# Cross attention and a routed FFN on one core: the first batch alone through the front, shared products between the gates

### What does this kernel compute?

```python
def _fp8_quant_dequant(x):                       # one scale for the whole tensor
    amax = jnp.max(jnp.abs(x))
    scale = 448.0 / jnp.maximum(amax, 1e-12)
    q = jnp.clip(x * scale, -448.0, 448.0).astype(jnp.float8_e4m3fn)
    return q.astype(jnp.float32) / scale

def _L0_xattn_ref(input, weight, bias):
    return jnp.einsum('bmk,bkn->bmn', _fp8_quant_dequant(input), _fp8_quant_dequant(weight)) + bias

def _L0_ffn_ref(x, gate_w, w1, w2, w3, sw1, sw2, sw3):
    def _swiglu(t, wa, wb, wo):
        return (jax.nn.silu(t @ wa.T) * (t @ wb.T)) @ wo.T
    t = x.reshape(-1, 256)
    scores = jax.nn.softmax(t @ gate_w.T, axis=-1)
    weights, indices = jax.lax.top_k(scores, 2)
    y = jnp.zeros_like(t)
    for e in range(16):
        w_e = jnp.sum(jnp.where(indices == e, weights, 0.0), axis=-1)
        y = y + _swiglu(t, w1[e], w3[e], w2[e]) * w_e[:, None]
    return (y + _swiglu(t, sw1, sw3, sw2)).reshape(x.shape)

x = x + _L0_xattn_ref(_layernorm(x), ctx_2048, mask_Bx1xS2_ff0)
x = x + _L0_ffn_ref(_layernorm(x), gate_w, w1, w2, w3, sw1, sw2, sw3)
```

### What was edited?

SyncE loads the gate and shared weights before it waits for the blanks. ScalarE and VectorE take batch 0 through scaling and rounding before batch 1; the last batch comes later. TensorE does the first shared product behind the gate of batch 0, and two more behind that of batch 1, ahead of the attention of batches 2 and 3. ScalarE rounds the up weights in the order 0 to 15, where it began with expert 8, and the last batch's LN stands ahead of all of them. GpSimd places the first rows before the LN scale of batch 2. In the loop VectorE makes the low parts of weights at the end of a step.

```diff
+HI_UPS = tuple(range(E))
...
+            sp.dma_start(gate[:, :, :].rearrange("p c e -> p (c e)"), gate_in).then_inc(gate_loaded, 16)
+            sp.dma_start(sw[:, :], sw_in).then_inc(sw_loaded, 16)
             sp.wait_ge(blank_made, 1)
             sp.dma_start(blank_rows, blank.unsqueeze(1).broadcast_to(list(blank_rows.shape))).then_inc(blanked, 16)
-            sp.dma_start(gate[:, :, :].rearrange("p c e -> p (c e)"), gate_in).then_inc(gate_loaded, 16)
-            sp.dma_start(sw[:, :], sw_in).then_inc(sw_loaded, 16)
...
             root(2)
+            add_mask(0)
             root(3)
-            for b in range(B):
+            for b in range(1, B):
                 add_mask(b)
...
             root(B + 1)
+            pool.wait_ge(blanked, 16)
+            pool.wait_ge(slots_made, 1)
+            place(0, 0)
+            place(0, 1)
             root(B + 2)
-            pool.wait_ge(blanked, 16)
-            place_batch(0)
+            place(1, 0)
             root(B + 3)
+            place(1, 1)
...
             scale_ctx(0)
-            scale_ctx(1)
             act.wait_ge(x_scale_made, 1)
             act.wait_ge(yT_done, NT)
             scale_x(0)
+            scale_ctx(1)
             scale_x(1)
             scale_ctx(2)
             scale_x(2)
-            scale_ctx(3)
-            scale_x(3)
             normalise(B)
             keep_xT(0)
             keep_xT(1)
+            scale_x(3)
+            scale_ctx(3)
             normalise(B + 1)
+            shared_silu(0)
             keep_xT(2)
             keep_xT(3)
-            down_hi(0)
+            down_hi(0, 1)
             normalise(B + 2)
-            down_hi(1, 2)
-            shared_silu(0)
-            down_hi(3)
+            shared_silu(1)
+            shared_silu(2)
             keep_xT(4)
             keep_xT(5)
-            down_hi(4, 5)
-            up_hi(8)
-            shared_silu(1)
+            down_hi(2)
             normalise(B + 3)
-            up_hi(9)
-            shared_silu(2)
+            down_hi(3)
+            shared_silu(3)
             keep_xT(6)
             keep_xT(7)
-            up_hi(10, 11)
-            shared_silu(3)
+            down_hi(4, 5)
+            up_hi(0, 1)
             act.wait_ge(chosen_made, B)
             a.activation(logits, logits_ps, ACT.Copy).then_inc(logits_kept, 1)
             down_hi(6, 7)
-            up_hi(12, 13, 14)
+            up_hi(2, 3)
             shared_silu(4)
-            up_hi(15, 0)
+            up_hi(4, 5, 6)
...
-            up_hi(5, 6, 7)
+            up_hi(12, 13, 14, 15)
...
-                dve.wait_ge(hi_up_made, UPS.index(e) + 1)
+                dve.wait_ge(hi_up_made, HI_UPS.index(e) + 1)
...
             round_ctx(0)
-            round_ctx(1)
             round_x(0)
             v.tensor_tensor(dequant, dq_x, dq_c, ALU.mult)
-            round_x(1)
+            round_ctx(1)
             attend(0)
             attended_moments(0)
+            round_x(1)
             round_ctx(2)
-            round_x(2)
             attend(1)
             attended_moments(1)
             choose(0)
+            round_x(2)
+            slots(0)
+            round_ctx(3)
             attend(2)
             attended_moments(2)
-            slots(0)
-            round_ctx(3)
+            shared_mul(0)
             round_x(3)
             choose(1)
+            shared_mul(1)
             attend(3)
             attended_moments(3)
+            shared_mul(2)
             slots(1)
-            shared_mul(0)
             choose(2)
-            shared_mul(1)
             slots(2)
+            shared_mul(3)
             down_lo(0)
-            shared_mul(2)
+            add_z(0)
             choose(3)
...
-                for _ in range(LO_AT.get(s, 0)):
-                    part, e = next(later)
-                    (up_lo if part == "up" else down_lo)(e)
                 if exists(s + 1):
                     ...
                 if exists(s):
                     dve.wait_ge(hT_hi_made, s + 1)
                     v.tensor_tensor(hT_lo[:, s % 2, :], hT_ps[:, 0:D], hT_hi[:, s % 2, :].bitcast(F32),
                                     ALU.subtract).then_inc(hT_split, 1)
+                for _ in range(LO_AT.get(s, 0)):
+                    part, e = next(later)
+                    (up_lo if part == "up" else down_lo)(e)
...
-                if s == 2:
+                if s == 1:
                     destinations(0, slice(0, E))
...
             gate_logits(0)
             gate_logits(1)
-            attention(2)
+            shared_up(0)
             prefix(0)
             turn_t(2)
             turn_t(3)
+            attention(2)
             gate_logits(2)
             gate_logits(3)
-            shared_up(0)
+            shared_up(1)
+            shared_up(2)
             attention(3)
-            prefix(1)
             turn_t(4)
             turn_t(5)
+            prefix(1)
             gate_logits(4)
             gate_logits(5)
-            shared_up(1)
-            prefix(2)
-            shared_up(2)
+            shared_up(3)
+            shared_down(0)
             turn_t(6)
             turn_t(7)
+            prefix(2)
             gate_logits(6)
             gate_logits(7)
-            shared_up(3)
             prefix(3)
-            shared_down(0)
             shared_up(4)
             shared_up(5)
```

More of the change, by code:

```diff
@@ L455, in _ @@
             down_hi(6, 7)
-            up_hi(12, 13, 14)
+            up_hi(2, 3)
             shared_silu(4)
-            up_hi(15, 0)
+            up_hi(4, 5, 6)
             shared_silu(5)
-            up_hi(1, 2)
+            up_hi(7, 8, 9)
             shared_silu(6)
             down_hi(8, 9, 10)
-            up_hi(3)
+            up_hi(10)
             shared_silu(7)
             down_hi(11)
-            up_hi(4)
+            up_hi(11)
             shared_silu(8)
-            up_hi(5, 6, 7)
+            up_hi(12, 13, 14, 15)
             def step(s):
@@ L736, in _ @@
             slots(3)
[L737 to L740, removed]
+            down_lo(2, 3, 4)
             shared_mul(4)
```

### Where does the old version spend its time?

One profiled execution on the slowest core, in us unless ns is written; L12 is line 12 of the kernel. 1 busy time (PEld: TensorE's weight loads), 2 busy tenths in 40 slices (PEclk: granted clock), 3 DMA queues, 4 the chain that ended last, 5 costly groups with the idle time before them and its releaser, 6 DMA issues.

```text
span 164.3 us, 2762 instructions
## 1 busy us (share of the span) xinstructions
PE 125.3 (76%) x737; PEld 102.4 (62%) x737; DVE 112.3 (68%) x319; ACT 94.9 (58%) x261; POOL 87.3 (53%) x119
## 2 busy tenths in 40 slices
PE   0255051999934999988899999998999999987720
PEld 0124021676723788857567788887999999966510
DVE  1888999798705358986989687778656555423594
ACT  3363992457518287858586555655776666657000
POOL 6799204247773527058785787667444444462000
PEclk9999999999997599999999999999999999999995
DMA  4899999999999962341223345632343320000973
GB/s 165 255 412 370 233 262 274 287 384 397 407 395 404 402 248 72 101 50 34 64 65 96 96 129 126 175 96 83 115 120 92 76 79 1 4 0 8 355 277 128
DMA packets 21359, 30.14 MB, mean 183 GB/s; under 512 B 7288, under 2 KB 15676, under 8 KB 21216
## 3 DMA queue, kind: packets, MB, share of 16 engines
q1 hardware_dynamic: 17328, 24.68, 45.6%
q0 software_dynamic: 4016, 5.29, 12.1%
HBM read 20.43 MB, written 13.33 MB: 206 GB/s over the span
## 4 chain that ended last, share of the span: by engine, by line
PE 33%; SPq 22%; DVE 16%; DMA 13%; issue 7%; ACT 5%; POOL 1%; DVEq 0%; POOLq 0%; ACTq 0%
SPq L238 12%; PE bank L998 9%; DMA hi_raw<-weights_dram 8%; SPq L239 6%; DVE w_lo L586 5%; PE bank L869 4%; DMA lo_raw<-y_pairs 4%; PE bank L882 3%; PE bank L987 3%; PE bank L1011 3%; PE bank L976 3%; DVE x L685 2%; DVE q_ctx L779 2%; ACT xT L477 2%; ACT w_hi L371 1%
## 5 line engine op out<-in xcount | busy, mean ns | idle before, releaser
L325 POOL DMA_INDIRECT y_pairs<-mx,ints x31 | 33.0, 1064 | 23.9 <-ACT mx L499 16.2
L869 PE MATMUL bank<-r,sw 128*128 128x256 f32 (+1 forms) x96 | 26.5, 428 | 1.2 <-DVE h_plain L600 1.2
L998 PE MATMUL bank<-w_hi,xT 128*128 (+1 forms) x92 | 24.0, 342 | 0.6 <-DVE w_lo L586 0.6
L307 POOL DMA_INDIRECT x_slots<-r x16 | 16.8, 1048 | 10.9 <-DVE r L631 6.5
L319 POOL DMA_INDIRECT x_slots<-r,ints x14 | 17.2, 1231 | 9.8 <-DVE r L658 5.9
L869 PEld LDWEIGHTS bank<-r,sw 128*128 128x128 f32 (+1 forms) x96 | 19.0, 205 | 5.5 <-DVE h_plain L600 2.0
L767 DVE TENSOR_TENSOR xT<-bank,xT 128x256 fp32r<-128x256 f32 x23 | 9.8, 425 | 11.0 <-ACT xT L477 11.0
L371 ACT ACTIVATE w_hi<-lo_raw 128x704 fp32r<-128x704 f32 x16 | 11.9, 781 | 6.9 <-DMA hi_raw<-weights_dram 6.7
L779 DVE TENSOR_TENSOR q_ctx<-q_ctx,bank 128x176 f32<-128x176 f32 x31 | 10.4, 336 | 7.8 <-ACT q_ctx L484 7.8
L484 ACT ACTIVATE q_ctx<-bank 128x176 f32<-128x176 f32 x31 | 9.8, 318 | 10.2 <-PE bank L998 7.3
L493 ACT ACTIVATE q_ctx<-q_ctx 128x48 f32<-128x48 f32 x31 | 7.5, 243 | 13.7 <-DVE q_ctx L779 11.3
(11 more groups left out here) (139 smaller groups left out, 327.9 us busy)
## 6 DMA issues: line engine op xcount, KB each, us to landing
lo_raw<-weights_dram SPq DMA_DIRECT2D x16, 480.0 KB, 12.3
x_slots<-lo_raw SPq DMA_DIRECT2D x1, 4144.0 KB, 21.2
xg<-x_slots SPq DMA_DIRECT2D x31, 128.0 KB, 2.1
hi_raw<-weights_dram SPq DMA_DIRECT2D x16, 128.0 KB, 12.7
lo_raw<-y_pairs SPq DMA_DIRECT2D x4, 512.0 KB, 5.2
sw<-shared_dram SPq DMA_DIRECT2D x1, 1088.0 KB, 23.7
x<-x_dram SPq DMA_DIRECT2D x4, 256.0 KB, 3.1
r<-context_dram SPq DMA_DIRECT2D x2, 512.0 KB, 6.7
```

The lines of the kernel that those rows point to most:

```text
L307: pool.indirect_dma_start(x_slots, bass.IndirectOffsetOnAxis(ap=pos[:, i, k:k + 1], axis=0), r1[:, i, :], None, bounds_check=MAXT * P - 1, ...
L325: pool.indirect_dma_start(y_dram, bass.IndirectOffsetOnAxis(ap=dest_of[:, j:j + 1], axis=0), yo[:, j % YSLOT, :], None, bounds_check=TOPK ...
L869: last = mm(up_ps[n % 2][0:m, part * S:(part + 1) * S], sw[:, w0:w0 + m], xT_all[:, b, c, :], start=(c == 0), stop=(c == DC - 1))
L998: last = mm(to, half[:, n % 2, c * P:(c + 1) * P], wt[:, bass.ds(e * row + c * UP, UP)], start=(q == 0), stop=(q == 3 * DC - 1))
```

### How fast was the old version?

| What | Value |
|---|---|
| Time, median of 3 runs | 165.97 us (165.43 to 166.09) |
| Profiled execution, its time and its span | 166.02 us, 164.3 us |
| Busy share of the span | TensorE 76%, VectorE 68%, ScalarE 58%, GpSimd 53% |
| TensorE clock granted over the span (mean) | 0.967 |
| Slices of 4.1 us with a granted clock under 0.9, the last slice aside | the 13th (0.7) and the 14th (0.5) |
| DMA engines busy | nine tenths or more in the 3rd to the 14th slice |
| Chain that ended last, by engine | TensorE 33%, DMA queue of SyncE 22%, VectorE 16%, DMA 13% |
| Most waiting of VectorE and ScalarE for each other, in the front | shared SwiGLU multiply for its silu, 10.3 us |

### Faster or slower?

Change in run time: -5.3%.

The changed kernel takes 156.87 us (median of 4 runs, 156.51 to 157.29) against 165.70 us before (4 runs, 165.38 to 166.09): a ratio of 0.9467 with a 95% interval of 0.9429 to 0.9505, 8.8 us less. Medians here count all runs while ratios leave out disturbed ones, so a median can lie above what its ratio gives.

A forecast was written before the change was run, and what follows sets the result against it. The order of work on ScalarE and TensorE ahead of the expert loop, not its amount, sets the time there. Front 5.37 + 1.8 - 1.5 = 5.7 us plus loop 2.3 us takes 8.0 us off 165.97 us: 158.0 us (154.5 to 162.0).

The forecast's parts named there:

- The wait of 5.37 us goes, and the slow product behind it loses 1.8 us: Ahead of the expert loop: ScalarE's 5.37 us wait for expert 8's weights goes; TensorE's shared product falls from 3.76 to 1.97 us.
- The slow product speeds up in the whole change too: On TensorE ahead of the loop: the shared product after the pause, 3.76 us instead of 1.97 us, should lose 1.8 us.
- The second and third batches lose 1.5 us behind the shared products: Ahead of the loop: batches 2 and 3 each stand behind a shared product of 1.97 to 3.76 us; 1.5 us lost.
- Three shared products in TensorE's pauses help: On TensorE ahead of the loop: the change gives its pauses three shared products; no separate size given.
- The loop gains 2.3 us by the order inside a step: Expert loop: the 0.88 us subtraction moves behind work the next product awaits; some seven steps gain 0.33 us each, 2.3 us.
- The strongest way to a slower kernel, three early products at 3.76 us each: Ahead of the loop: they delay batches 2 and 3 by 11.3 us, about 9 given back: 168 us; slower had chance 0.04.

### Why was the prediction right, and where its steps were not?

The forecast was 158.0 us (154.5 to 162.0) for a kernel that takes 156.87 us; of the 165.97 us that it started from it took off 8.0 us, and 165.70 - 156.87 = 8.8 us was measured.

The main cause is one order in ScalarE's list. Before, it rounded the up weights from expert 8 on while the weights arrive from expert 0 on, waited 5.37 us for those of expert 8, and had the last batch's LN behind that wait. With only the rounding order changed to 0 to 15, and nothing else, the kernel took 158.86 us against 165.87 us (ratio 0.9598, 0.9542 to 0.9654): 7.0 us of the 8.8 us. This order is enough for the gain. The change also moves the LN ahead of all rounding of up weights, and whether that alone would do as much was not tried.

Point by point:

- *The wait of 5.37 us goes, and the slow product behind it loses 1.8 us.* The forecast put them at 7.2 us together, and the mechanism was right. With the rounding order alone the last LN started 4.70 us earlier (49.45 to 44.75 us), the last gate took 1.06 us in place of 1.89 us, the shared product behind it 1.97 us in place of 3.76 us, and the first expert product came 77.34 - 70.11 = 7.23 us earlier. That the sum met the forecast is in part luck: the LN gained 0.67 us less than the wait, and the faster gate, which the forecast did not count, gave 0.80 us. The LN stood behind the wait because ScalarE works through its list in order: the LN's scale was ready at 43.49 us, and the LN still started only behind the rounding, at 49.45 us. The Trainium skill ("TensorE: Matmul & The Clock Gate", section "Architectural detail: the array is 16× 32×32, not 1× 128×128") says that the queues of ScalarE and VectorE are strictly first in, first out. The trace agrees for ScalarE with these two times.
- *The slow product speeds up in the whole change too.* Here the step failed as it was put. The change opened another pause of TensorE, of 2.58 us, before the last batch's slots are counted, and behind it two products took 5.98 us where they take 3.62 us with the rounding order alone. The granted clock fell there again: 0.50, the lower level of 1.2 GHz, from 51 to 54 us, and 0.8, 0.5 and 0.7 in the three slices around it. The Trainium skill ("TensorE: Matmul & The Clock Gate", "Part 1: The HAM clock gate (the "warmup" mystery)", section "What's actually happening") says that TensorE's clock is 2.4 GHz when busy and 1.2 GHz by default and after idling. The trace agrees in kind. The slow stretch cost next to nothing: in the profiled execution with a shared product moved into the pause the clock stayed up, and the first expert product came only 0.37 us earlier. Before that product all rows must be placed and the slots of tokens beyond an expert's first tile merged; with the pause filled VectorE's list came to the merging 1.05 us sooner, and there waited 0.60 us for GpSimd's last placement.
- *The second and third batches lose 1.5 us behind the shared products.* Mis-sized. The LN of the third batch did come 2.6 us later (36.40 to 39.04 us), but that of the second, with the batches' new order, came 1.6 us earlier (31.91 to 30.35 us) and that of the last 0.66 us earlier than with the rounding order alone. With the first four shared products and the first shared down product back at their old places the first expert product came 0.85 us earlier (70.45 to 69.60 us), and that is the most that the early products cost in these traces.
- *Three shared products in TensorE's pauses help.* No help is seen. With the products back at their old places and all else changed the kernel took 155.97 us, against 156.87 us with them; the intervals of the two ratios overlap (0.9368 to 0.9462 and 0.9429 to 0.9505), so the runs tell no gain and no sure loss.
- *The loop gains 2.3 us by the order inside a step.* The loop gained 2.67 us, but the term hid a second edit, so that the number came out near is in part luck. Steps fell from 2.33 to 1.99 us as forecast. Yet the loop order alone brought 1.0 us on the kernel before (ratio 0.9940), and with the rounding and loop orders alone the loop gained only 1.1 us over the rounding order, since the scatters, GpSimd's writes of each step's rows to memory, ran late and TensorE waited 1.09 us behind them. Making the addresses of these writes (the destinations) one step earlier, a line that the forecast did not count, brought the other 1.5 us of the loop (61.94 to 60.41 us).
- *The strongest way to a slower kernel, three early products at 3.76 us each.* They took 3.47, 1.97 and 1.97 us, and the last batch's LN came earlier, not later (49.45 to 44.09 us).

Three small edits on the kernel before, the rounding order, the loop order and the destinations one step earlier, reach 157.11 us and the ratio 0.9452 (0.9399 to 0.9505), as much as the whole change with 0.9467 (0.9429 to 0.9505). What is left, the first batch alone, the products, the earlier loads and the split placement, nets to nothing that these runs can tell. The early loads, the first batch's order and the LN's new place were not tried by themselves.

### What carries over to other kernels?

When an engine with a fixed list converts data that a queue delivers, convert in the order of delivery, and look which later, unrelated entry stands behind the wait; here it was the last batch's LN, on which the end of the front hung. Filling a pause of the busiest engine is worth only what the next bound lets through, so look first for the chain that starts the next stage. An edit that speeds up a loop can run into the engine that drains it: check that the drain starts early enough.

### What did the runs show of the hardware that was not expected?

The fall of the granted clock behind a pause of 2.58 us stretched two products by 5.98 - 3.62 = 2.36 us, and with the pause filled and the clock up the first expert product came 0.37 us earlier only (70.45 to 70.08 us, one trace of each). The row of granted clocks does not show every slow stretch: before the change the shared product at 35.45 us took 3.76 us and the one of equal size at 42.42 us 1.97 us, and the granted clock reads 1.00 in both. So a row that does not fall has to be read together with the time of the products. GpSimd's placements of 128 rows each run mostly 1.27 to 1.28 us from start to start when nothing holds them; in the changed kernel the last twelve stand back to back from 45.95 to 60.35 us, and with the pause filled the merging waited 0.60 us for the last of them (0.46 us in the kernel before with the three small edits), so the front was closer to this bound than its page told.
